# Epsilon of sixteen layer norms added by VectorE instead of GpSimd

### Which function is being tuned?

```python
def _layernorm(x, axis=-1, eps=1e-05):
    m = jnp.mean(x, axis=axis, keepdims=True)
    v = jnp.var(x, axis=axis, keepdims=True)
    return (x - m) / jnp.sqrt(v + eps)
...
# x: (32, 256, 128), adj: (32, 256, 256), float32
x = _layernorm(x + attention_8_heads(x, adj))   # layer norm T: softmax, projection, sigmoid
x = _layernorm(x + gin_relu(x, adj))            # layer norm C: adj @ x, two dense layers
x = _layernorm(x + gin_rms_silu(x, adj))        # layer norm D: adj @ x, RMS norm, SiLU
x = _layernorm(x + attention_4_heads(x, adj))   # layer norm F: softmax
```

### Which lines change?

The addition of epsilon moves from the head of GpSimd's `rsqrt` to the end of VectorE's `moments`, where it first waits for the aggregations. GpSimd then waits for the sum instead of for the aggregations. The order of the steps on every engine is as before.

```diff
@@ moments (VectorE)
                         last = nc.vector.bn_aggr(mv[s][p][:, b, :], stats[s][p][:, b, :])
                     last.then_inc(sig.mv, 1)
+                    dve.wait_ge(sig.mv, count("vector", "moments", g, s))
+                    nc.vector.tensor_scalar(ve[s][p][:, :], mv[s][p][:, :, 1], EPS[s], None, ALU.add).then_inc(sig.ve, 1)
@@ rsqrt (GpSimd)
                     p, done = g % 2, count("gpsimd", "rsqrt", g, s)
-                    pool.wait_ge(sig.mv, count("vector", "moments", g, s))
-                    nc.gpsimd.tensor_scalar(ve[s][p][:, :], mv[s][p][:, :, 1], EPS[s], None, ALU.add).then_inc(sig.ve, 1)
+                    pool.wait_ge(sig.ve, count("vector", "moments", g, s))
                     if s == "T":
                         nc.gpsimd.tensor_scalar(minus_mean[p][:, :], mv[s][p][:, :, 0], -1.0, None,
                                                 ALU.mult).then_inc(sig.mean_turned, 1)
-                    pool.wait_ge(sig.ve, done)
                     nc.gpsimd.tensor_tensor(rstd[s][p][:, :], ve[s][p][:, :], minus_half[:, :],
                                             ALU.pow).then_inc(sig.rstd, 1)
```

### What did one profiled run look like?

How to read it: one execution, slowest core, us unless ns; L and a number is a source line. 1 busy time by engine, 2 the same in 40 slices (tenths; PEclk the granted TensorE clock), 3 DMA queues, 4 the chain that set the end, 5 groups by cost and what they waited for, 6 DMA issues and landing times.

```text
span 134.1 us, 2700 instructions; the slowest of 8 cores (131.5 to 134.1 us)
## 1 busy us (share of the span) xinstructions
PE 122.3 (91%) x787; PEld 91.5 (68%) x787; DVE 114.7 (86%) x387; ACT 92.0 (69%) x223; POOL 53.4 (40%) x95
## 2 busy tenths in 40 slices
PE   6999999999999999999999999999998897888710
PEld 2389564679579975999898978777686754645210
DVE  6736279997999999999999989589789997999991
ACT  4002279999999889969832596765699678999300
POOL 2000408406003892095076276914341634182341
PEclk9995599999999999999999999999999999999985
DMA  4699971000000000000000000000000000001012
GB/s 128 178 287 232 329 234 45 5 0 0 2 0 5 0 0 0 7 0 2 0 5 0 0 0 0 10 0 0 0 0 0 0 5 0 0 0 39 7 39 78
DMA packets 4574, 5.49 MB, mean 41 GB/s; under 512 B 336, under 2 KB 3920, under 8 KB 4560
## 3 DMA queue, kind: packets, MB, share of 16 engines
q1 hardware_dynamic: 4560, 5.32, 13.8%
HBM read 4.79 MB, written 0.52 MB: 40 GB/s over the span
## 4 chain that ended last, share of the span: by engine, by line
PE 79%; DVE 8%; ACT 7%; issue 3%; POOLq 1%; DVEq 0%; POOL 0%; ACTq 0%
PE bank L538 22%; PE bank L525 11%; PE bank L550 6%; PE bank L577 5%; DVE Wt L960 3%; ACT Wt L725 3%; PE bank L486 3%; PE bank L650 3%; PE bank L508 3%; PE bank L622 3%; PE bank L568 3%; PE bank L594 3%; PE bank L456 3%; PE bank L559 3%; PE bank L475 2%
## 5 line engine op out<-in xcount | busy, mean ns | idle before, releaser
L725 ACT ACTIVATE Wt<-bank,minus_E,E 128x256 f32<-128x256 f32 x96 | 46.1, 578 | 0.4 <-PE bank L508 0.2
L960 DVE SCALAR_TENSOR_TENSOR Wt<-Wt,E,limit 128x256 f32<-128x256 f32 x96 | 44.3, 524 | 0.1
L538 PE MATMUL bank<-G,Wt 128*128 128x129 f32 x256 | 31.8, 276 | 0.0
L538 PEld LDWEIGHTS bank<-G,Wt 128*128 128x128 f32 x256 | 30.3, 191 | 1.6 <-issue 1.1
L525 PE MATMUL bank<-Wp,xT 128*128 128x512 f32 x32 | 16.8, 624 | 0.0
L982 DVE SCALAR_TENSOR_TENSOR zsum<-bank,rden,zsum 128x128 f32<-128x128 f32 x56 | 15.5, 343 | 0.3
L1159 POOL TENSOR_TENSOR row_R<-row_R 40x256 f32<-40x256 f32 (+1 forms) x6 | 4.7, 787 | 18.6 <-ACT row_R L697 18.6
L681 ACT COPY G<-bank 128x512 f32<-128x512 f32 x16 | 9.4, 602 | 2.1 <-PE bank L525 2.0
L508 PE MATMUL bank<-row_R,select 72*128 72x256 bf16 x48 | 9.1, 277 | 0.7 <-POOL row_R L1162 0.6
L622 PE MATMUL bank<-Wt,V 128*64 128x256 f32 x64 | 9.2, 390 | 0.2 <-DVE Wt L960 0.2
L1127 POOL TENSOR_TENSOR x_twice<-zsum,x_twice 128x256 f32<-128x256 f32 x3 | 3.1, 1030 | 14.6 <-ACT zsum L742 14.6
(11 more groups left out here) (143 smaller groups left out, 239.7 us busy)
## 6 DMA issues: line engine op xcount, KB each, us to landing
adjT<-adjT SPq DMA_DIRECT2D x4, 256.0 KB, 10.0
late_sb<-late SPq DMA_DIRECT2D x1, 833.0 KB, 12.2
rows_sb<-row_pack SPq DMA_DIRECT2D x1, 704.0 KB, 10.4
xT<-xT SPq DMA_DIRECT2D x4, 128.0 KB, 6.9
fpw_sb<-fpw SPq DMA_DIRECT2D x1, 512.0 KB, 7.1
x_in<-x SPq DMA_DIRECT2D x4, 128.0 KB, 11.3
out<-x SPq DMA_DIRECT2D x4, 128.0 KB, 1.8
fold_sb<-fold SPq DMA_DIRECT2D x1, 320.0 KB, 3.4
```

What stands on the lines that cost most here:

```text
L538: mm = pe.matmul(out_bank[:, k:k + GV], Wt[p][:, m, h, n * P:(n + 1) * P], G[p][:, m, h, :], start=m == 0, stop=m == NB - 1)
L725: nc.scalar.activation(weight_buffer[s][p][:, m, h, :], bank(g, f"spread{s}", c)[:, k * N:(k + 1) * N], ACT.Relu, scale=E[s][p][:, m, h:h ...
L960: nc.vector.scalar_tensor_tensor(out=w, in0=w, scalar=E2[s][p][:, m, h:h + 1], in1=limit[g][:, m, :], op0=ALU.add, op1=ALU.min).then_inc(s ...
```

### How fast was the old version?

| | before |
|---|---|
| time, median of 3 | 135.87 us (135.84 to 135.87) |
| profiled execution, its time | 135.84 us |
| its span on the slowest core | 134.1 us |
| spans of the 8 cores | 131.5 to 134.1 us |
| TensorE busy | 122.3 us (91%) |
| VectorE busy | 114.7 us (86%) |
| ScalarE busy | 92.0 us (69%) |
| GpSimd busy | 53.4 us (40%) |
| chain that ended last | TensorE 79%, VectorE 8%, ScalarE 7%, issue 3% |

### What happened to the run time?

Change in run time: +1.7%.

| | before | after |
|---|---|---|
| time, median | 135.86 us (135.84 to 135.87) | 138.21 us (138.07 to 138.29) |
| ratio | | 1.0169, 95% interval 1.0153 to 1.0185 |
| span of the slowest core | 134.1 us (core 3) | 136.3 us (core 2) |
| VectorE busy | 114.7 us | 118.2 us |
| GpSimd busy | 53.4 us | 49.7 us |

The kernel became 2.35 us slower. First, from the page after: the busy times, and the chain that ended last by engine.

What follows compares the result with a forecast made beforehand. TensorE was taken to set the pace from 60 to 80 us, with VectorE nearly as full; in the tail the chain also crosses VectorE. +0.6 - 0.12 - 0.1, about +0.4 us, gave 136.25 us, range 135.7 to 137.0.

Steps and rivals of the forecast that it cites:

- up to 95 us nearly all of it vanishes behind TensorE: Up to 95 us: nearly all of VectorE's added time, of 3.2 us in the whole kernel, hides behind a fully busy TensorE.
- The size of one addition: Each of sixteen moved additions takes 0.2 us of VectorE: about 0.15 to 0.17 us plus a short drain.
- The tail: After 95 us, where TensorE no longer fills the stretch: added VectorE time does not vanish; about +0.4 us net.
- three additions on the path: Tail, behind aggregations at 103 us (D, graph 2), 124 us (F, graph 1) and before graph 3's reciprocal at 128.13 us: +0.6 us.
- an earlier power: Power starting sooner in the last layer norm and in D gives back 0.12 us and 0.1 us.
- The last power: Last layer norm: power starts some 0.28 us after the aggregation, 0.12 us sooner than before.
- VectorE's waits for the power in layer norm D: Waits of 2.6 us in two places shrink by some 0.3 us each; only 0.1 us counted on the chain.
- The strongest contrary way: Earlier reciprocal roots shorten both D waits on the path, tail additions fall into VectorE's idle time: 135.4 us; faster by over 0.2%: 0.18.

### Why was the prediction wrong?

The prediction said 136.25 us, 0.4 us slower; the kernel took 138.21 us, 2.35 us slower. The direction was right, the size was not.

**The main cause.** VectorE executes its list in order and was the engine with no room, though the chain of waits before named TensorE for 79% of the span. Fourteen of the sixteen moved additions took 0.17 us there, and most pushed VectorE's next step by 0.20 us; two, beside a GpSimd step on 256 elements, took 0.32 and 0.53 us. Sixteen times 0.2 us make 3.2 us; with what came back and what collided, the end came 2.2 us later on the same core. With an extra copy of the addition on VectorE and GpSimd's work left as it was, the kernel took 138.53 us. With the addition taken away from GpSimd and put nowhere, it took 135.46 us. So the cost lies in VectorE's time, and the relief of GpSimd alone is worth about half a microsecond.

**The step that failed: "up to 95 us nearly all of it vanishes behind TensorE".** It rested on TensorE's 20.00 busy us out of 20.00 from 60 to 80 us, though VectorE stood at 19.26 us there. TensorE's number says nothing of room: with an offset of 0.42 us from the start taken out, TensorE was 0.12 us early at 60 us and 0.71 us late at 80.54 us, and it read 20.00 of 20.00 us all the same. The handoffs were the place to look, and the last of them shows it best. Before, the first aggregate product of graph 3 began at 83.40 us, 0.69 us after ScalarE began the scaling that it needs; after, with TensorE openly waiting, it was 0.64 us. The room there was about 0.05 us. Five additions stand ahead of that layer norm's aggregation in VectorE's list: four pushed it by 0.20 us each, and one, itself slowed beside a GpSimd step, by 0.35 us. Other steps that ran beside GpSimd, one 0.40 us shorter and one 0.31 us longer, nearly cancelled. The aggregation came 1.2 us later and the product 1.18 us later. With the addition moved in layer norms T and C alone (the first two of a graph's four), the product was also 1.18 us late and the end 1.04 us late; the kernel took 136.97 us, against 135.96 us for the kernel before in the same runs. The Trainium skill, Perfetto Trace Analysis, section "Identifying the Most-Contended Engine", warns that matmul busy share is a poor measure of how near TensorE is to its limit; this trace agrees, with 20.00 of 20.00 us in both kernels while TensorE fell 0.8 us behind.

**The size of one addition was right.** 0.2 us was forecast, worked out from the aggregations; the traces show 0.17 us for the instruction and 0.20 us of shift at the next step, except for the two slowed ones.

**The tail was mis-sized.** It was forecast at +0.4 us net, from three additions on the path less what an earlier power gives back; from 83 us to the end another 2.21 - 1.18 = 1.03 us came on. The three additions that were counted (D of graph 2, F of graphs 1 and 2) cost 0.21, 0.20 and 0.14 us, about as forecast, and the last layer norm gave back 0.1 us. Shorter waits for the power gave back 0.14 us. Missed were the addition in D of graph 3, in front of attention weights that TensorE waits for (0.20 us), the one in F of graph 0 (0.13 us net: it took 0.53 us itself, and the weight step behind it got 0.43 us shorter), and what looks like a collision, which cost 0.36 us and which no run isolates: weight steps of VectorE, which build attention weights, at 105 us.

Timeline of core 3 before around it (VectorE's four weight steps, GpSimd's two subtractions):

```profile
103.54 2.02 DVE L960 SCALAR_TENSOR_TENSOR Wt<-Wt,E,limit 128x256 f32<-128x256 f32 x4
...
104.56 0.72 POOL L1159 TENSOR_TENSOR row_R<-row_R 36x256 f32<-36x256 f32 x1
...
105.36 0.67 POOL L1162 TENSOR_TENSOR row_R<-row_R 4x256 f32<-4x256 f32 x1
```

and after:

```profile
104.38 2.38 DVE L960 SCALAR_TENSOR_TENSOR Wt<-Wt,E,limit 128x256 f32<-128x256 f32 x4
...
105.00 0.73 POOL L1159 TENSOR_TENSOR row_R<-row_R 36x256 f32<-36x256 f32 x1
105.80 0.67 POOL L1162 TENSOR_TENSOR row_R<-row_R 4x256 f32<-4x256 f32 x1
```

Four weight steps took 2.38 instead of 2.02 us. VectorE came 0.84 us later, GpSimd's subtractions only 0.44 us, as the power ahead of them had started sooner. Two of the four steps now began right behind the start of a subtraction and took 0.84 and 0.83 us; before, one did. With the addition moved in layer norms D and F alone (the last two of the four) the kernel took 137.83 us, but there a lower TensorE clock on the slowest cores took part; on a core without it the last scaling came 0.9 us later than before.

**What was forecast to come back did, and was small.** The last power started 0.28 us after the aggregation, as forecast, against 0.41 us. VectorE's waits for the power in layer norm D shrank from 2.6 to 1.4 us, twice what was forecast; they were 1.4 us without any epsilon too, with VectorE's work as before. But with the extra copy on VectorE and all of GpSimd's work in place they were 1.7 us, so much of the shrinkage comes without GpSimd being relieved. Little of it reached the end, as VectorE ran into other waits behind it. The forecast looked at the handoff in the last layer norm and in D; in T of graph 3, on the path at 83 us, nothing came back (0.58 against 0.55 us), because the negated mean had been moved behind the sum. The strongest contrary way that was named, shorter waits in D and additions that fall into idle time, 135.4 us in all, needed VectorE's time to be free; the run without any epsilon, where it was, reached 135.46 us.

### What carries over to other kernels?

Before moving work to an engine, take the handoffs where its results go to the engine that sets the pace, and subtract the producer's start from the consumer's. Compare the gap with one at which the consumer openly waits (0.64 us here, against 0.69 us). Where they differ by a few hundredths of a microsecond, a step added ahead is paid nearly in full, whatever the busy share of the consumer. A tiny operation on a nearly full engine that runs its list in order cost 0.2 us each time here; taking it off an engine that is 40% busy gained 0.5 us in all, most of it where VectorE stood waiting at the very end.

### What did the runs show of the hardware that was not expected?

- A two-input VectorE step that starts just after a 256-wide GpSimd step can take much longer. A weight step's median is 0.477 us. In the two traces of core 3, every weight step of over 0.8 us after 40 us overlapped a 256- or 512-wide GpSimd step. The reverse occurs too: at 117 us before, three weight steps kept 0.48 us beside a GpSimd subtraction of the same width, which took 1.31 us where it had taken 0.61 us at 112.51 us. No run took the overlap away alone, so this is a coincidence in time that holds in each instance, not an isolated cost. The Trainium skill, SBUF — State Buffer, section "SBUF: two separate sides", says that the two engines share a pair of ports which whoever comes first holds for its whole instruction; the 0.83 us against 0.48 us agrees with that.
- A longer wait of TensorE was followed by a lower clock on some cores, and there it cost more than itself. With the addition moved in layer norms D and F alone, the wait ahead of a transpose grew by 0.57 us (0.41 to 0.98 us), the granted clock fell to 1.2 GHz behind it on five of eight cores, and sixteen products took 3.70 instead of 2.23 us. With the whole change, four of eight cores show the drop, here core 6 in its busy times by stretch:

```profile
107.60:111.00 3.40, 3.40 (x17) 2.51 (x16) 3.33 (x10) 1.91 (x5) 0.27 (x1) 0.50 0.00 0
```

  Those four spans were 134.3 to 135.1 us. The slowest core, core 2 with 136.3 us, kept the full clock (1.00 from 100 to 115 us), so the drop does not explain the measured 138.21 us. The wait alone does not decide: it was 0.98 us on all eight cores of both runs, and 0.41 us on the eight cores before, none of which shows the drop. Why some cores were spared was not settled.
- An earlier power was followed by lost VectorE time elsewhere. Without any epsilon, VectorE's steps on core 3 started 0.37 us ahead of those before at 99 us, behind shorter waits for the power. At 105 us two weight steps instead of one took over 0.8 us, while GpSimd's subtractions ran, and the lead fell to 0.01 us.
